# Messages of two edge steps in one VectorE instruction, in the edge pass of graph 2

### What does this kernel compute?

```python
def _L1_gnn_ref(x, edge_index, W, a_src, a_dst, gamma, beta):   # 6250 nodes, 106250 edges, H = 8 heads of D = 32
    src, dst = (edge_index[0], edge_index[1])
    hh = (x @ W).reshape(n, H, D)
    s_src = jnp.einsum('nhd,hd->nh', hh, a_src)
    s_dst = jnp.einsum('nhd,hd->nh', hh, a_dst)
    scores = jax.nn.leaky_relu(s_src[src] + s_dst[dst], negative_slope=0.2)
    m = jax.ops.segment_max(scores, dst, num_segments=n)
    e = jnp.exp(scores - m[dst])
    denom = jax.ops.segment_sum(e, dst, num_segments=n)
    alpha = e / denom[dst]
    msgs = hh[src] * alpha[:, :, None]
    out = jax.ops.segment_sum(msgs, dst, num_segments=n).reshape(n, H * D)
    out = out + x
    ...

# reference(), after the arguments are gathered
x = x + _L0_gnn_ref(_layernorm(x, axis=-1), ...)             # graph 1: attention over the same edges
x = x + _L0_ffn_ref(_layernorm(x, axis=-1)[None], ...)[0]    # feed-forward of the top half of the nodes
x = x + _L1_gnn_ref(_layernorm(x, axis=-1), edge_index, ...) # graph 2: where the change acts
x = x + _L1_ffn_ref(_layernorm(x, axis=-1)[None], ...)[0]    # eight experts, two per node
```

### Which lines change?

Each VectorE multiplication makes the messages of two neighbouring steps: the operands get one more axis of length two, and the semaphore `s_msg` counts pairs instead of steps, so that its waits in the other engines are halved. In `turn` the eight pairs and some of the softmax chain's operations have other places among the sums. The computed values are the same.

```diff
@@ -890,7 +890,7 @@
             for n in range(count):
                 for u in range(CH):
                     if n >= slots and u % QU == 0:
-                        pool.wait_ge(s_msg, (n - slots) * CH + u + QU)
+                        pool.wait_ge(s_msg, ((n - slots) * CH + u + QU) // 2)
                     step = n * CH + u
                     nc.gpsimd.indirect_dma_start(ring[:, n % slots, u, :], None, g.head_rows,
                                                  bass.IndirectOffsetOnAxis(g.step_src[:, step:step + 1], 0)
@@ -925,7 +925,8 @@
                 pe.wait_ge(s_den, k + 1)
                 for u in range(QU):
                     i = k * QU + u
-                    pe.wait_ge(s_msg, i + 1)
+                    if u % 2 == 0:
+                        pe.wait_ge(s_msg, i // 2 + 1)
                     if i >= BANKS:
                         pe.wait_ge(s_add, i - BANKS + 1)
                     nc.tensor.matmul(ps_agg[i % BANKS][:, 0:AGG], sel[:, q % 2, u, :], msg[:, q % 2, u, :],
@@ -1059,7 +1060,7 @@
                 if a is not None:
                     act.wait_ge(s_prob, a + 1)
                     if a >= 2:
-                        act.wait_ge(s_msg, (a - 1) * CH)
+                        act.wait_ge(s_msg, (a - 1) * CH // 2)
                     nc.scalar.activation(prob[:, a % 2].rearrange("p h u -> p (h u)"), prob_e, ACT.Copy).then_inc(s_weights, 1)
                     one_hot(a, 1)
 
@@ -1178,15 +1179,17 @@
                 nc.vector.scalar_tensor_tensor(by_head, shrinks.unsqueeze(2).to_broadcast([P, H, HC]), 1.0, by_head,
                                                ALU.add, ALU.mult).then_inc(s_v, 1)
 
-            def message(b, *steps):
-                for u in steps:
-                    q = u // QU
-                    v.wait_ge(s_weights, b + 1)
-                    if b * quarters + q >= 2:
+            def messages(b, *pairs):
+                for pair in pairs:
+                    q, u = pair // 2, pair * 2
+                    if pair == 0:
+                        v.wait_ge(s_weights, b + 1)
+                    if pair % 2 == 0 and b * quarters + q >= 2:
                         v.wait_ge(s_agg, (b * quarters + q - 1) * QU)
-                    nc.vector.tensor_tensor(msg[:, q % 2, u % QU].rearrange("p (h c) -> p h c", c=HC)[:, :, 0:HD],
-                                            ring[:, b % slots, u, 0:D].rearrange("p (h d) -> p h d", h=H),
-                                            prob[:, b % 2, :, u].unsqueeze(2).to_broadcast([P, H, HD]), ALU.mult).then_inc(s_msg, 1)
+                    nc.vector.tensor_tensor(msg[:, q % 2, u % QU:u % QU + 2].rearrange("p u (h c) -> p u h c", c=HC)[:, :, :, 0:HD],
+                                            ring[:, b % slots, u:u + 2, 0:D].rearrange("p u (h d) -> p u h d", h=H),
+                                            prob[:, b % 2].rearrange("p h u -> p u h")[:, u:u + 2, :].unsqueeze(3)
+                                            .to_broadcast([P, 2, H, HD]), ALU.mult).then_inc(s_msg, 1)
 
             def add(b, at, *steps):
                 for u in steps:
@@ -1224,44 +1227,39 @@
 
             def turn(a, b):
                 at = rows_of(b, 0)
-                message(b, 0, 1, 2, 3)
+                messages(b, 0, 1)
                 dst_part(a)
-                message(b, 4, 5)
+                messages(b, 2)
                 rescale(b, at[0])
                 both_parts(a)
                 add(b, at, 0)
                 leaky(a)
-                message(b, 6)
+                messages(b, 3)
                 add(b, at, 1)
-                message(b, 7)
+                tails_of(a)
                 add(b, at, 2)
-                tails_of(a)
+                heads_of(a)
                 add(b, at, 3)
-                heads_of(a)
-                message(b, 8)
+                messages(b, 4)
                 add(b, at, 4)
-                message(b, 9)
+                before(a)
                 add(b, at, 5)
-                before(a)
-                message(b, 10)
                 row_forward(a)
+                messages(b, 5)
                 add(b, at, 6)
                 row_backward(a)
-                message(b, 11)
                 add(b, at, 7)
                 at = rows_of(b, 1)
-                message(b, 12)
+                messages(b, 6)
                 top_of(a)
                 add(b, at, 8)
-                message(b, 13)
                 drop_of(a)
                 add(b, at, 9)
                 after(a)
-                message(b, 14)
+                messages(b, 7)
                 carry_of(a)
                 add(b, at, 10)
                 forward(a)
-                message(b, 15)
                 add(b, at, 11)
                 backward(a)
                 add(b, at, 12)
@@ -1272,12 +1270,12 @@
 
             def final(b):
                 at = rows_of(b, 0)
-                message(b, 0, 1, 2, 3, 4, 5, 6, 7)
+                messages(b, 0, 1, 2, 3)
                 rescale(b, at[0])
                 add(b, at, 0, 1, 2, 3)
-                message(b, 8, 9, 10, 11)
+                messages(b, 4, 5)
                 add(b, at, 4, 5, 6, 7)
-                message(b, 12, 13, 14, 15)
+                messages(b, 6, 7)
                 at = rows_of(b, 1)
                 add(b, at, 8, 9, 10, 11, 12, 13, 14, 15)
```

### Where does the old version spend its time?

How to read it: one execution, slowest core, us unless ns; L and a number is a source line. 1 busy time by engine, 2 the same in 40 slices (tenths; PEclk the granted TensorE clock), 3 DMA queues, 4 the chain that set the end, 5 groups by cost and what they waited for, 6 DMA issues and landing times. The chain is left out here.

```text
span 5438.7 us, 71381 instructions
## 1 busy us (share of the span) xinstructions
PE 4022.8 (74%) x16146; PEld 2869.8 (53%) x16282; DVE 3316.6 (61%) x8419; ACT 1806.6 (33%) x4997; POOL 2246.3 (41%) x2262
## 2 busy tenths in 40 slices
PE   6877777767777665996786577777775328999998
PEld 4544445444454443885674344444443226777776
DVE  3378877888888876666208677777777873111111
ACT  1333333333333320231121355555553112333332
POOL 2255445455554511000114677777774211333332
PEclk8988888888888876998797688878887559999999
DMA  2555445454554513231116444444442351111111
GB/s 83 185 145 141 134 139 140 136 142 136 143 141 132 140 58 99 79 95 54 40 47 194 119 109 111 111 108 111 110 111 73 115 191 20 31 31 31 32 31 27
DMA packets 316122, 553.60 MB, mean 102 GB/s; under 512 B 63430, under 2 KB 213782, under 8 KB 315856
## 3 DMA queue, kind: packets, MB, share of 16 engines
q0 software_dynamic: 137120, 388.63, 27.1%
q1 hardware_dynamic: 178736, 161.98, 9.7%
HBM read 459.75 MB, written 90.62 MB: 101 GB/s over the span
## 5 line engine op out<-in xcount | busy, mean ns | idle before, releaser
L404 POOL DMA_INDIRECT attend_ring<-kv_rows,all_step_src x880 | 860.1, 977 | 840.0 <-DVE attend_msg L734 622.1
L895 POOL DMA_INDIRECT edge_ring<-head_rows,all_step_src x880 | 863.7, 981 | 281.4 <-issue 253.5
L442 PE MATMUL attend_ps_agg<-attend_msg,attend_sel 128*128 128x264 f32 x1760 | 644.5, 469 | 358.4 <-DVE attend_msg L734 279.4
L931 PE MATMUL edge_ps_agg<-edge_msg,edge_sel 128*128 128x264 f32 x1760 | 638.0, 500 | 225.1 <-ACT edge_sel L1016 74.5
L442 PEld LDWEIGHTS attend_ps_agg<-attend_msg,attend_sel 128*128 128x128 f32 x1760 | 353.9, 225 | 571.5 <-DVE attend_msg L734 223.4
L931 PEld LDWEIGHTS edge_ps_agg<-edge_msg,edge_sel 128*128 128x128 f32 x1760 | 384.5, 241 | 410.3 <-ACT edge_sel L1016 160.4
L2678 DVE TENSOR_TENSOR moe_gl<-moe_ps_h,moe_act 128x341 f32<-128x341 f32 x210 | 107.8, 513 | 776.5 <-PE moe_ps_h L2596 776.5
L429 PE MATMUL attend_ps_q<-graph_qa,attend_sel_t 128*128 x1760 | 566.4, 454 | 12.9 <-ACT attend_sel_t L544 10.3
L2596 PE MATMUL moe_ps_h<-experts_w,moe_xt 128*128 x1680 | 501.4, 451 | 0.6 <-ACT moe_xt L2627 0.6
L641 DVE TENSOR_TENSOR attend_prod<-attend_ps_q,attend_ring 128x512 f32<-128x512 f32 x440 | 301.2, 685 | 298.8 <-PE attend_ps_q L429 236.8
L746 DVE SCALAR_TENSOR_TENSOR graph_qa<-graph_qa,all_step_same,attend_ps_agg 128x264 f32 x880 | 418.6, 476 | 24.4 <-DVE graph_qa L746 11.8
(11 more groups left out here) (423 smaller groups left out, 6357.7 us busy)
## 6 DMA issues: line engine op xcount, KB each, us to landing
attend_ring<-kv_rows,all_step_src POOLq DMA_INDIRECT x880, 3.6
edge_ring<-head_rows,all_step_src POOLq DMA_INDIRECT x880
kv_rows<-qkv_kv SPq DMA_DIRECT2D x25, 512.0 KB, 3.0
experts_w<-in_w_t SPq DMA_DIRECT2D x16, 682.0 KB
attend_mask<-run_starts SPq DMA_DIRECT2D x440, 8.1 KB
edge_mask<-run_starts SPq DMA_DIRECT2D x440, 8.1 KB
head_rows<-hds_hh SPq DMA_DIRECT2D x25, 264.0 KB, 3.0
qkv_x<-in_x SPq DMA_DIRECT2D x25, 256.0 KB
```

Of the source, the lines that this page charges most:

```text
L404: nc.gpsimd.indirect_dma_start(ring[:, step % RING1, :], None, g.kv_rows, bass.IndirectOffsetOnAxis(g.step_src[:, step:step + 1], 0)).then ...
L442: nc.tensor.matmul(ps_agg[i % BANKS][:, 0:AGG], sel[:, q % 2, u % QU, :], msg[:, q % 2, u % QU, :], start=True, stop=True).then_inc(s_agg, 1)
L895: nc.gpsimd.indirect_dma_start(ring[:, n % slots, u, :], None, g.head_rows, bass.IndirectOffsetOnAxis(g.step_src[:, step:step + 1], 0)).th ...
L931: nc.tensor.matmul(ps_agg[i % BANKS][:, 0:AGG], sel[:, q % 2, u, :], msg[:, q % 2, u, :], start=True, stop=True).then_inc(s_agg, 1)
```

### What were the times without the change?

| what | value |
|---|---|
| time, median of 3 runs | 5428.6 us (5422.1 to 5440.6) |
| the profiled execution's own time, and its span | 5440.44 us, 5438.7 us |
| busy over the span | PE 4022.8, DVE 3316.6, POOL 2246.3, ACT 1806.6 us |
| L895 POOL gathers, first and last start | 3021.9 and 4152.4 us |
| L1187 DVE messages, first and last start | 3067.8 and 4182.9 us |
| 3500 to 3900 us: DVE busy, PE busy, granted PE clock | 305.3 of 400, 286.8 of 400, 0.82 to 0.83 |
| waits in 3500 to 3900 us, L1102 for the landing of its gathered rows | 36.8 us in 18 |

### What happened to the run time?

Slower: a run takes 1.3% more time than it did.

With the change the kernel takes 5508.49 us (median of 6 runs, 5501.52 to 5518.05), against 5437.56 us before in the same comparison (6 runs). The ratio is 1.0131, 95% interval 1.0109 to 1.0153: 71 us slower. The profiled execution has a span of 5505.6 us.

A forecast was written before the change was run, and what follows sets the result against it. The prediction took GpSimd's gathers to bound graph 2's pass in steady state, so only the tail behind the last landing would gain: 5428.6 - 1.6 = 5427 us, with a range of 5412 to 5440 us.

The forecast's parts named there:

- What bounds the pass: Graph 2's steady state: GpSimd bounds it, issuing 311 gathers of 0.986 us in 400 us; VectorE waits 1.9 us per chunk.
- The cost of a pair: VectorE's message instruction for two steps: some 0.69 us, or about 0.62 us of the queue in a run.
- VectorE's chain gets 0.6 us shorter or more: VectorE's 18.07 us chain per turn: eight pairs save 0.6 us, and the new places may free as much again.
- Behind the last landing the change gains 1 to 2 us: Last turn and final chunk, after the last landing at 4156.4 us: 16 pairs at most, 1 to 2 us gained.
- In steady state all of it turns into a longer wait for the gather, worth nothing: Graph 2's steady state: VectorE's shortened chain only waits longer for gathered rows, so the saving there is worth nothing.
- Nothing else of the program moves: Rest of the program: no change in time beyond the 1 to 2 us gained behind the last landing.
- strongest way to a slower kernel: GpSimd's 880 gathers: longer VectorE instructions double the 40 ns excess, 35 us more, 5463 us; chance of slower 0.08.

### Why was the prediction wrong?

The main cause of the 71 us is that GpSimd's gathers, which bound the pass of graph 2, are held up by VectorE's message instructions, and longer messages hold them longer. The gathers' busy time rose from 863.7 to 934.1 us over the same 880 instructions, +70.4 us. With the pairs kept but the weights read from PSUM, so that a message has only one SBUF operand, it was 832.6 us and the kernel took 5406.17 us, ratio 0.9953 to the kernel before. The prediction had them keep their length.

- **What bounds the pass: right.** The prediction read that GpSimd issues gathers with nothing but 0.3 us of issue between them and that VectorE waits 1.9 us per chunk for their landing. After the change GpSimd is as full, with 292 gathers in 400 us for 311, and VectorE waits 2.8 us per chunk.
- **The cost of a pair: right.** It was worked out as 0.69 us from the cost per element, 0.62 us of it in a run of messages; measured were 680 ns, and 2.50 us for four in a run. VectorE's messages fell from 345.3 to 294.5 us busy.
- **VectorE's chain gets 0.6 us shorter or more: wrong, without consequence.** A chunk takes 16 x 1.286 = 20.6 us from first to last gather before and 16 x 1.366 = 21.9 us after. Less the wait for the landing, VectorE's part went from 18.6 to 19.1 us. What it saved went into waits on TensorE: in 3500 to 3900 us the wait ahead of the copy of the running maximum rose from 17.5 us in 20 to 35.2 us in 19 times. No run took these waits away. That they cost nothing here is read from GpSimd, which is as full as before.
- **Behind the last landing the change gains 1 to 2 us: right.** From the first operation behind the last landing to the start of the last sum it is 31.6 us, and was 33.0 us.
- **"In steady state all of it turns into a longer wait for the gather, worth nothing" and "Nothing else of the program moves": this is the step that failed.** It took the gather's 0.986 us as given, and so put the change of the gathers at nothing; measured were 70.4 us more. The prediction had noticed that the mean lies 40 ns above the median of 946 ns and had named a stretch by longer VectorE instructions as its strongest way to a slower kernel, but at a chance of 0.08 and at 35 us, by doubling the excess. Over the whole pass the excess over the median grew from 35 to 116 ns, 3.3 times. That way was the right mechanism, under-weighted and mis-sized.
- **Why the excess more than doubled.** A gather that starts during a message waits for what is left of it, so the stretch goes with the number of hits times the time left. 193 gathers were above 0.98 us before, by 0.16 us on average (31.2 us / 193); after, 307 by 0.33 us (102.1 us / 307). Those with a message under way 0.125 us after their start make up 67 of the 70 us: 162 of them were stretched before, by 23.6 us in all, and 251 after, by 90.7 us. The prediction let the excess only double, and it thought that fewer hits were possible, since half as many messages start. For gathers that start at random that would be so: with the lengths of 0.414 and 0.680 us less 0.127 us, over 1130.5 and 1200.6 us, an estimate is 197 hits before and 178 after. But the starts are not random. In the changed kernel the third gather of a chunk is stretched in 48 of 55 chunks and each of the first two in 4; in the kernel before it was 35, 7 and 2. That the pairs meet more gathers, and earlier in the message, is thus a matter of how gathers and chain lie to each other; why they came to lie so is not shown.
- **Length against places.** The turn of the changed kernel also has a new order. With pairs in the order of before the kernel took 5495.95 us, ratio 1.0117; with single messages in the new order 5452.71 us, ratio 1.0037. The length of the instruction, in the places where it meets the gathers, carries most of the loss. The new order adds a smaller part, mostly through the same stretch: 16.4 us of gather time with single messages, 7.3 us with pairs (934.1 less 926.8).
- **Whether the hold is the cause.** Reading the weights from PSUM leaves the message's length, the pairs and their places as they are, and takes the stretch away: 175 gathers start while a message has more than 0.2 us left, and none of them is above 0.98 us, where in the changed kernel all 245 of them were. Then pairs (5406.17 us) and single messages (5400.82 us) are the same within their intervals. The prediction's view of the chain, that the change is worth nothing behind the gathers, holds only where the gathers are not held.

### What carries over to other kernels?

Where one engine bounds a stretch, ask what the change does to the length of that engine's instructions, not only to the waits around them: a mean above the median of identical instructions (981 against 946 ns here) was in this kernel a collision that was already being paid, 31 us of it. Merging two VectorE instructions of two SBUF operands saves VectorE time but lengthens the time that a gather is shut out by one of them (here from at most 0.29 to at most 0.55 us, an estimate from 414 and 680 ns less 0.127 us), so beside the full GpSimd queue the short instructions were the cheaper ones. Better still was one operand in PSUM, which in this pass was worth 30 us for single messages and about 97 us for pairs (ratios 0.9953 and 1.0131 to the kernel before).

### What did the runs show of the hardware?

- A gather issued by GpSimd is held by a VectorE multiplication of two SBUF tensors if it starts while that runs, and its record grows by what was left of the multiplication less 0.117 to 0.133 us: so it was for all 245 gathers of the changed kernel that started with more than 0.2 us of a message left. Of 34 gathers there that started 0.08 to 0.10 us ahead of a message, none was held.
- A softmax scan of two SBUF tensors held gathers too: 49 of 49 that started during it in the changed kernel, by 7.6 us in all.
- A sum with one PSUM operand (0.40 us) did not hold the gather that started 0.03 us after it, nor any of the 75 gathers of the changed kernel that started with more than 0.2 us of such a sum left.
- A gather was not always let in between two back-to-back messages: in the new order with single messages one took 1.72 us instead of 0.95 us, until both were over. In the changed kernel the gather at 3600.95 us, under two back-to-back pairs from 3600.36 to 3601.67 us, was not held at all:

```profile
3600.36 1.31 DVE L1189 TENSOR_TENSOR edge_msg<-edge_ring,edge_prob 128x512 f32<-128x512 f32 x2 [1.13 <-ACT edge_prob L1064]
...
3600.95 0.94 POOL L895 DMA_INDIRECT edge_ring<-head_rows,all_step_src  x1 [0.30 <-issue]
```

What decides between the two stays open.
